# A graph layer on one core: edge blocks that begin at multiples of 16 edges instead of 32, and one bound per unit instead of two

## What was changed

A granule has 16 edges instead of 32, so that a window of 128 edges is 8 granules instead of 4, and a unit's first window begins at a multiple of 16 edges. The edge list has 13 columns of 128 granules instead of 7. The table used to be counted with two bounds per unit: the granules that end before the unit's lowest node give its start, and the granules that begin before its end give the number. Now only the starts are counted. The number of granules of a unit is the start of the next unit, minus its own start, plus one. So the second half of each comparison (`high_row`), the copy of the granules' first destinations, and a quarter of the constants loaded go; and there are 13 comparisons and 13 summing matmuls 256 columns wide, where there were 14 comparisons 256 wide and 7 matmuls 512 wide.

```diff
-GRAN = 32
+GRAN = 16
 PER_WINDOW = P // GRAN
...
-        const = sb("const", [P, P + UNIT + 2 * UNITS * P])
+        const = sb("const", [P, P + UNIT + UNITS * P])
...
-        high_row = const[:, P + UNIT + UNITS * P:]
...
-        ends = sb("ends", [P, 2, GC])
+        ends = sb("ends", [P, GC])
...
-            nc.vector.tensor_copy(ends[:, 0, :], granules[:, :, 1])
-            step(nc.vector.tensor_copy(ends[:, 1, :], granules[:, :, 2 * GRAN - 1]))
+            step(nc.vector.tensor_copy(ends[:, :], granules[:, :, 2 * GRAN - 1]))
...
             for a in range(GC):
-                for e, (end, bound) in enumerate(((1, low_row), (0, high_row))):
-                    nc.vector.tensor_scalar(behind[a][:, e * UNITS * P:(e + 1) * UNITS * P], bound,
-                                            ends[:, end, a:a + 1], None, ALU.is_gt).then_inc(behind_ready, 1)
+                nc.vector.tensor_scalar(behind[a][:, 0:UNITS * P], low_row, ends[:, a:a + 1], None,
+                                        ALU.is_gt).then_inc(behind_ready, 1)
...
-            step(nc.vector.scalar_tensor_tensor(n_gran[:, :], ps_g1[0][0:1, U:2 * U], float(PER_WINDOW - 1),
-                                                start_row[0:1, :], ALU.add, ALU.subtract))
+            for s, after in ((0, P), (1, 1)):
+                last = nc.vector.scalar_tensor_tensor(n_gran[:, s * P:(s + 1) * P], start_row[:, after:after + P],
+                                                      float(PER_WINDOW), start_row[:, s * P:(s + 1) * P],
+                                                      ALU.add, ALU.subtract)
+            step(last)
...
             for a in range(GC):
-                pe.wait_ge(behind_ready, 2 * a + 2)
-                last = nc.tensor.matmul(ps_g1[0][:, :], ones_r[:, :], behind[a], start=a == 0, stop=a == GC - 1)
+                pe.wait_ge(behind_ready, a + 1)
+                last = nc.tensor.matmul(ps_g1[0][:, 0:UNITS * P], ones_r[:, :], behind[a][:, 0:UNITS * P],
+                                        start=a == 0, stop=a == GC - 1)
             last.then_inc(behind_summed, 1)
 
             for bank in ps_hT + ps_g2:
-                nc.tensor.matmul(bank[:, :], ones_r[:, :], behind[0], start=True, stop=True).then_inc(primed, 1)
+                for half in range(2):
+                    last = nc.tensor.matmul(bank[:, half * UNIT:(half + 1) * UNIT], ones_r[:, :],
+                                            behind[0][:, 0:UNIT], start=half == 0, stop=True, skip_group_check=True)
+                last.then_inc(primed, 1)
```

More of the change, by code:

```diff
@@ L923 @@
     low = np.full((UNITS, P), float(n_nodes), np.float32)
-    high = low.copy()
     for g in range(groups):
@@ L927 @@
             low[s, g] = (g * UNITS + s) * UNIT
-            high[s, g] = low[s, g] + UNIT
     i = np.arange(P)
     consts = np.concatenate([i[:, None] < i[None, :], np.tile(np.arange(UNIT), (P, 1)),
-                             np.tile(low.reshape(-1), (P, 1)), np.tile(high.reshape(-1), (P, 1))],
+                             np.tile(low.reshape(-1), (P, 1))],
                             axis=1).astype(np.float32)
```

## The computation

```python
def _L0_gnn_ref(x, edge_index, W1, b1, W2, b2):
    src, dst = (edge_index[0], edge_index[1])
    agg = jax.ops.segment_sum(x[src], dst, num_segments=N_NODES)
    h = x + agg
    h = jax.nn.relu(h @ W1 + b1)
    h = h @ W2 + b2
    return jax.nn.relu(h)
x = _layernorm(x + _L0_gnn_ref(x, edge_index, L0_gnn_W1, L0_gnn_b1, L0_gnn_W2, L0_gnn_b2), axis=-1)
```

## The kernel as it stood

| what | value |
|---|---|
| time, median of 3 runs | 2549.23 us (2548.65 to 2552.17) |
| profiled execution: its time, its span | 2548.61 us, 2546.8 us |
| PE (matmul) busy | 2495.7 us, 98% of the span |
| DVE, ACT, POOL busy | 1445.7 us, 1549.6 us, 582.9 us |
| chain that ended last, by engine | PE 97%, DMA 1%, DVE 1%, issue 1% |
| chain that ended last, its two largest lines | PE ps_g L826 86%, PE ps_hT L826 11% |
| DMA issues of window records | side_base_rec x196, side_more_rec x99 |
| mean granted TensorE clock | 0.991 of full speed |

### One profiled run, no edit

One profiled execution on the slowest core, in us unless ns is written; L12 is line 12 of the kernel. 1 busy time (PEld: TensorE's weight loads), 2 busy tenths in 40 slices (PEclk: granted clock), 3 DMA queues, 4 the chain that ended last, 5 costly groups with the idle time before them and its releaser, 6 DMA issues.

```text
span 2546.8 us, 52116 instructions
## 1 busy us (share of the span) xinstructions
PE 2495.7 (98%) x11802; PEld 2062.2 (81%) x11803; DVE 1445.7 (57%) x2977; ACT 1549.6 (61%) x2649; POOL 582.9 (23%) x998
## 2 busy tenths in 40 slices
PE   5999999999999999999999999999999999999997
PEld 4788888888888888888888888888888888888886
DVE  5566655656565655555555555555555555555554
ACT  3465666656666666666666666666666666666664
POOL 4332222222222222121121211212212112121121
PEclk7999999999999999999999999999999999999999
DMA  6455444454544443544444444444354444444441
GB/s 196 147 163 184 146 169 161 143 187 139 172 146 170 144 169 134 174 139 150 157 139 170 143 146 158 140 163 156 132 171 139 151 157 136 169 147 142 162 135 69
DMA packets 187102, 389.24 MB, mean 153 GB/s; under 512 B 54392, under 2 KB 54392, under 8 KB 174496
## 3 DMA queue, kind: packets, MB, share of 16 engines
q1 hardware_dynamic: 111888, 209.23, 24.7%
q10 hardware_dynamic: 51568, 102.41, 10.7%
q0 software_dynamic: 23600, 77.12, 9.6%
HBM read 286.53 MB, written 102.86 MB: 153 GB/s over the span
## 4 chain that ended last, share of the span: by engine, by line
PE 97%; DMA 1%; DVE 1%; issue 1%; DVEq 0%; ACT 0%; SPq 0%; POOL 0%; POOLq 0%; ACTq 0%
PE ps_g L826 86%; PE ps_hT L826 11%; DMA side_more_gath<-in_x,side_more_rec 0%; DMA side_more_rec<-by_dst 0%; DVE side_more_lo L702 0%; DMA following<-in_edges 0%; DVEq L242 0%; PE ps_g L807 0%; SPq L338 0%; SPq L333 0%; ACT side_more_hi L473 0%; DVE side_more_local L695 0%; ACT rows L518 0%; DVE hT_lo L716 0%; DVE uses_row L687 0%
## 5 line engine op out<-in xcount | busy, mean ns | idle before, releaser
L826 PE MATMUL ps_g<-hT_hi,w_hi 128*128 128x512 f32 x1568 | 620.4, 396 | 1.4 <-DVE hT_lo L716 1.4
L826 PE MATMUL ps_g<-w_hi,hid_hi 128*128 128x512 f32 x1564 | 621.0, 397 | 0.0
L826 PE MATMUL ps_g<-hT_hi,w_lo 128*128 128x512 f32 x1568 | 620.6, 396 | 0.0
L826 PE MATMUL ps_g<-hT_lo,w_hi 128*128 128x512 f32 x1568 | 619.7, 395 | 0.0
L826 PE MATMUL ps_g<-w_hi,hid_lo 128*128 128x512 f32 x1564 | 618.0, 395 | 0.0
L826 PE MATMUL ps_g<-w_lo,hid_hi 128*128 128x512 f32 x1564 | 615.1, 393 | 0.0
L502 ACT ACTIVATE hid_hi<-ps_g,b_col 128x512 fp32r<-128x512 f32 x392 | 270.0, 689 | 500.3 <-PE ps_g L826 500.3
L722 DVE TENSOR_TENSOR hid_lo<-ps_g,hid_hi 128x512 fp32r<-128x512 f32 x392 | 269.3, 688 | 499.5 <-ACT ps_g L503 499.5
L732 DVE SCALAR_TENSOR_TENSOR rows<-ps_g,rows 128x512 f32 (+1 forms) x391 | 270.5, 692 | 316.2 <-PE ps_g L826 210.7
L492 ACT CAST hT_hi<-ps_hT 128x512 fp32r<-128x512 f32 x392 | 211.2, 594 | 385.8 <-PE ps_hT L826 385.8
L424 POOL TENSOR_TENSOR inv_std<-var_eps,minus_half 128x4 f32<-128x4 f32 x98 | 102.0, 1041 | 1338.5 <-DVE var_eps L751 1338.5
(11 more groups left out here) (75 smaller groups left out, 2115.6 us busy)
## 6 DMA issues: line engine op xcount, KB each, us to landing
xT_in<-in_xT SPq DMA_DIRECT2D x98, 1024.0 KB, 5.7
rows<-in_x SPq DMA_DIRECT2D x97, 1024.0 KB, 6.5
out<-rows ACTq DMA_DIRECT2D x97, 1024.0 KB, 4.3
side_base_rec<-by_dst SPq DMA_DIRECT2D x196, 1.0 KB, 1.7
side_base_gath<-in_x,side_base_rec POOLq DMA_INDIRECT x196, 3.5
rows<-in_W SPq DMA_DIRECT2D x2, 1024.0 KB, 8.8
side_more_rec<-by_dst SPq DMA_DIRECT2D x99, 1.0 KB, 2.8
side_more_gath<-in_x,side_more_rec POOLq DMA_INDIRECT x99, 6.2
```

What stands on the lines that cost most here:

```text
L826: return nc.tensor.matmul(out_, a, b, start=start, stop=stop, skip_group_check=True)
```

## A guess before measuring

The prediction took TensorE, with 97% of the chain of waits, to bound the kernel. Its terms, -10.4 us for windows, -0.4 us for comparisons and +1.3 us for loads, gave about -9.5 us: 2539.5 us, between 2532 and 2546.5.

## Measured

| | before | after |
|---|---|---|
| time, median | 2549.51 us (2548.65 to 2552.17) | 2534.96 us (2534.22 to 2535.17) |
| span of the profiled execution | 2546.8 us | 2533.2 us |
| further windows (`side_more_rec` issues) | 99 | 91 |

What follows compares the result with a forecast made beforehand.

Steps and rivals of the forecast that it cites:

- TensorE's matmuls set the time, 0.95 us for each window: Whole kernel: the number of matmuls sets the time; each window is eight one-hot matmuls, 0.95 us on the chain.
- TensorE never stands idle past the start-up: Chain of waits after the start-up: TensorE's work is 97% of the chain and it has no idle time there.
- 11 windows go: Further windows of all units: 99 become about 88, saving 10.4 us on TensorE's path.
- the late units: Units from near the 49th to near the 87th: half the lead takes away about 9 further windows.
- the earlier ones: Earlier units: half the lead takes away 2 to 3 further windows.
- units that count a block too many: Units whose successor starts exactly on a block boundary: one block too many counted, buying back about 1 window.
- the start costs about 0.9 us more: Start of the kernel: block load and constants add 1.3 us, comparisons and a copy save some 0.4 us.
- The load of the edge blocks: Start, 4.37 us on the chain: twice as many half-size pieces, 1.5 us more allowed, partly paid by smaller constants.
- The comparisons: Start, where counting matmuls wait for them: 13 instead of 14 and one copy fewer save some 0.4 us.

## Looking back

### Why the prediction was right in sum, and where its steps missed

**Main cause, shown.** The change makes the kernel about 14 us faster because the shorter lead (the edges between the start of a unit's first window and the unit's own first edge) takes eight further windows of 128 edges away, and one of them was worth as much as the other seven and more. Seven were plain work of a TensorE that never waits, eight one-hot matmuls or 0.95 us each: eight added windows in a late part of the changed kernel cost 7.58 us of TensorE's chain. The eighth was the fifth further window of the first unit of the second group, and cost 8.3 us alone, with the wait and the slow clock that it brings: adding just that one to the changed kernel brought the time from 2535.0 to 2543.1 us. With the old lead put back and all else changed, the kernel took 2552.97 us, more than the 2548.70 us of the kernel before. So the gain comes from the lead, less 3.2 us that the change costs at the start; 1.7 us at the very end are not explained.

**That TensorE's matmuls set the time, 0.95 us for each window: right,** for all windows but those near the start.

**That TensorE never stands idle past the start-up: this step failed.** It was judged from a chain of waits in which TensorE has 97%, and the second group was not looked at. The kernel has four buffers for the further windows of a unit; a fifth goes in a second round, which the program order puts behind other work. The timeline of VectorE in the kernel before shows it:

```profile
88.77 0.69 DVE L702 TENSOR_TENSOR side_more_lo<-side_more_gath,side_more_hi 128x512 fp32r<-128x512 f32 x1
89.37 1.28 DVE L722 TENSOR_TENSOR hid_lo<-ps_g,hid_hi 128x512 fp32r<-128x512 f32 x2
92.20 0.16 DVE L695 TENSOR_TENSOR side_more_local<-side_more_rec,const 128x1 f32<-128x1 int32 x1 [1.55 <-issue]
92.40 0.51 DVE L699 TENSOR_SCALAR side_more_onehot<-const,side_more_local 128x256 fp32r<-128x256 f32 x1
92.82 0.67 DVE L702 TENSOR_TENSOR side_more_lo<-side_more_gath,side_more_hi 128x512 fp32r<-128x512 f32 x1
```

VectorE first prepares the other unit's windows and two parts of the hidden layer, goes 1.55 us without such work before the second round (in the chain these are loads of the table's counts into registers, lines 242 and 265), and only then makes the fifth window's one-hot and low part. TensorE waits 4.85 us for that, and then works at a granted clock of 0.50 for 5.3 us, which costs 2.6 us more. After the change the unit needs four further windows and no second round: 7.4 us that the prediction did not have.

That the change hit this window is luck of this set of edges. An estimate from the distribution of the destinations: the unit holds nodes 512 to 767 and gets about 25,000 x (sqrt(768/50,000) - sqrt(512/50,000)) = 569 edges on average, which fit into five windows (640 edges) even with the longest lead of 31. Here the old kernel needed six.

**That 11 windows go: the term was mis-sized, 8 went** (99 to 91), 7.6 us instead of 10.4 us. By the gathers, the late units, whose own edges are about a window or fewer, lost 7 (from 20 to 13 past 630 us) where 9 were expected; the earlier ones lost 1 (from 79 to 78) where 2 to 3 were expected, less about one bought back by units that count a block too many. The estimate was a mean over random block positions, and this is one set of edges; whether the mean itself was too high, no run shows.

**That the start costs about 0.9 us more: wrong in its parts and in its size; it costs 3.2 us.** The load of the edge blocks was expected 1.3 us longer in all, with twice as many pieces of half the size; that was an allowance that no row gave. It took 3.86 us instead of 4.37 us, and between 3.86 and 4.49 us in the five kernels with blocks of 16, so no clear difference is left. The comparisons were expected 0.4 us shorter; instead VectorE paused for 3.58 us after the fourth one. The change gives the table 13 columns, and the sorting branch, skipped for sorted edges, is unrolled once per column, so that the code behind it moved. With that branch unrolled for 7 columns again (which leaves out part of the sorting of unsorted edges), and no executed instruction changed, the pause went and the kernel took 2531.85 us. Then the 0.4 us came as forecast: from the copy of the blocks' last destinations (8.75 us) to the reading of the table (13.27 us) it took 4.5 us, where the kernel before took 4.9 us (8.99 to 13.91 us).

That the pause is a wait for code to arrive is argued, and not shown. In the changed kernel the queue named instruction moved two packets just then, between 11 and 12 us, as a row of its DMA shows:

```profile
q14 instruction: 2, 0.02, 4.4%
```

The Trainium skill, in "Runtime: NRT & Kernel Launch", section "Instruction fetch mechanics", says that engines fetch code in blocks of 16 KiB through a DMA queue of their own, and that the cost of crossing a block is mostly hidden. The two packets of 0.02 MB are of the size of such a block; if the pause is such a crossing, its 3.58 us were not hidden here. But the packets do not tell the cases apart: the queue also moved two between 11 and 13 us with the short branch, and two between 12 and 13 us in the kernel before, where nothing paused, and the rows do not name the engine that they were for. What is shown is that the place of the code makes the pause.

**The end.** Of the 13.6 us between the two spans, 1.7 us lie behind the last matmul (13.7 against 12.0 us). In both kernels the last store is issued 7.7 us after the last matmul, and it lands in 4.0 and 3.9 us, so nearly all of it lies behind that store, where no row explains it. The stretch is 13.7 us with the old lead put back as well, and 12.0 to 12.1 us in the changed kernel with one window added, with eight added and with the skipped branch made short. This stays open.

So the forecast of 2539.5 us, in a range from 2532 to 2546.5, held the measured 2534.96 us in part by luck, as errors partly cancelled: it had 2.8 us too much gain for the windows and 2.3 us too little cost for the start, and it lacked 7.4 us of gain from the second round and 1.7 us at the end. Together that is 4.0 of the 4.5 us between forecast and measurement; the rest is rounding and the distance of the medians from the profiled executions.

### What to carry to other kernels

When a change takes away a few of many equal pieces of work, look in the trace where each one lies: those that fill one more round of a small set of buffers can cost many times their own work (here 8.3 us against 0.95 us), and a mean price hides it. A chain that is 97% one engine says little on its first 4%, where its waits are; look at those stretches by themselves. And count code that is not run: an unrolled branch that is skipped still moves what stands behind it.

### What the hardware showed that was not expected

- Placement of code alone was worth 3.6 us at the start: the first product began at 76.69 us with the longer skipped branch and at 73.10 us with the shorter one, with the same executed instructions.
- One wait of 4.85 us of TensorE brought a second price: the granted clock was 0.50 (1.2 GHz) for the 5.3 us behind it, and the 52 matmuls behind the wait (two windows and 36 dense ones) took 2.6 us longer than at the full clock. With one window added to the changed kernel the wait was 4.63 us, and 52 such matmuls took 2.7 us longer.
- Blocks loaded as twice as many pieces of half the size landed with no clear difference (3.86 to 4.49 us on the chain in five kernels, against 4.37 us in the kernel before; 208 KB instead of 224 KB, and 320 KB of constants ahead of them instead of 448 KB). What the smaller pieces cost by themselves was not measured.
